# Staging the cross weights' halves over the probabilities' memory, with the small narrow loads moved behind them

## The diff under test

- The halves of stage 1 are staged in `probs`, the memory of the exponentials, in place of `ctx_t`. Those of stage 7 stay in `src_t`.
- The stores count on two semaphores, one for each stage. The first exponential waits for the stores of stage 1; the context's fifth piece (j = 4, the first that writes `src_t`) waits for those of stage 7. The context's first four pieces wait for none.
- The narrow loads leave SyncE's opening and become eight pieces of its planned program, due 6 us apart in the plan; the biases are put in order at the norm ahead of the first narrow stage, in place of the first `gate` piece.
- The splits are placed at the very front of the plan.
- Nearly all tables of due times, and the weights of the plan's durations (WEIGH), have other numbers. The diff shows some of them.

```diff
 SPLITS = [(s, g) for s in (1, 7) for g in range(H // 2)]
+NARROW_PARTS = 8
 AFTER = {
-    0: {"load": 3.2022, "stats": 0.748, "ln": 1.0684, "ctx": 0.0},
+    0: {"load": 0.0, "stats": 0.0, "ln": 3.2468, "ctx": 0.0},
...
 LAST_SUM_AFTER = {
-    0: 2.0412, 1: 0.657, 6: 5.6197, 7: 3.2455
+    0: 11.6425, 1: 0.8198, 6: 8.0657, 7: 2.3024
 }
 SCALE_AFTER = {
-    0: -1.2218, 1: -0.1542, 6: 9.1556, 7: -2.5453
+    0: -2.3713, 1: 7.4168, 6: 3.9759, 7: -0.7768
 }
...
 GAP = {
-    0: 1.8866, 1: 12.0862, 6: 2.5203, 7: 11.421, 3: 13.8912, 4: 32.8257, 9: 16.4101, 10: 12.3563
+    0: 7.674, 1: 12.0862, 6: 3.0622, 7: 11.5295, 3: 10.8088, 4: 26.1543, 9: 16.7035, 10: 11.8981
 }
...
+    for i in range(2):
+        put(-600.0 + i, "fetch", i)
     for i in range(len(SPLITS)):
-        put(2.0 + 6.0 * i, "split", i)
+        put(-590.0 + i, "split", i)
+    for i in range(NARROW_PARTS):
+        put(6.0 + 6.0 * i, "narrow", i)
     clock, units = 0.0, iter(UNITS)
...
@@ -573,7 +579,10 @@
             on("DVE", 0.4, *([("SP", ("pre", 1, u - u % 2 - 1, of_kind(1, "ctx")[-1]))] if u >= 2 else []))
         elif kind == "stats":
             first = ("first", s, u, m)
-            on("DVE", 0.8, what=first)
+            if (s, u, sub) == (3, 0, 3):
+                on("DVE", 1.4, ("SP", ("narrow", NARROW_PARTS - 1)), what=first)
+            else:
+                on("DVE", 0.8, what=first)
             on("POOL", 1.0, ("DVE", first))
             on("DVE", 1.25, ("POOL", one))
         elif kind == "ln":
...
@@ -600,7 +609,7 @@
             on("PE", 0.7, ("DVE", ("first", s, u, m)))
             on("DVE", 0.6, pe)
         elif kind == "fold":
-            on("PE", 0.6, *([("ACT", here(m - 1))] if j else []))
+            on("PE", 0.6, *([("ACT", here(m - 1))] if j else [("SP", ("narrow", NARROW_PARTS - 1))]))
             on("ACT", 0.8, pe)
             if j:
...
@@ -783,6 +794,8 @@
                     deps.append(("DVE", ("job", n, t.last_low)))
             self.part("PE", "scores", due, one, (0.45 if t.wide else 0.12) * tiles, deps, 0.25)
         deps = [("PE", ("scores", g - g % 2))]
+        if g == 0:
+            deps.append(("SP", ("split", len(SPLITS) // 2 - 1)))
         if g >= PROBS:
             deps += self.chunk_parts(g - PROBS)
         self.part("ACT", "exp", due, one, 0.58 if tiles == 2 else 0.38, deps)
@@ -823,9 +836,15 @@
         self.part("POOL", "scale", due, one, 0.75, [("DVE", ("job", un.n, un.t.sum_job)), ("ACT", ("close", un.n))])
 
     def split(self, due, one):
-        self.part("ACT", "split", due, one, 0.4, [])
+        self.part("ACT", "split", due, one, 0.4, [("SP", ("fetch", one[1] * 2 // len(SPLITS)))])
         self.part("DVE", "split", due, one, 0.55, [("ACT", one)])
         self.part("SP", "split", due, one, 0.6, [("DVE", one)], 4.0)
+
+    def fetch(self, due, one):
+        self.part("SP", "split", due, one, 0.6, [], (1.0, 4.0)[one[1]])
+
+    def narrow_weights(self, due, one):
+        self.part("SP", "narrow", due, one, 3.6 if one[1] < 4 else 1.9, [], 2.5)
 
     def expand(self, due, one):
         un = UNITS[one[1]]
@@ -1124,7 +1143,7 @@
 
         kv_in = {1: region[0:DC, N_MOD * P:N_MOD * P + H // 2 * 3 * P].rearrange("p (g k c) -> p g k c", k=3, c=P),
                  7: region[0:DC, 0:H // 2 * 2 * P].rearrange("p (g k c) -> p g k c", k=2, c=P)}
-        kv_out = {1: ctx_t[:, :, :, :].rearrange("p u l k -> p (u l k)")[:, 0:H * 3 * P]
+        kv_out = {1: probs[0:DC, :, :].bitcast(F16).rearrange("p g n -> p (g n)")[:, 0:H * 3 * P]
                   .rearrange("p (g k l c) -> p g k l c", k=3, l=2, c=P),
                   7: src_t[:, :, :, :].rearrange("p u l k -> p (u l k)")[:, 0:H * 2 * P]
                   .rearrange("p (g k l c) -> p g k l c", k=2, l=2, c=P)}
@@ -1167,7 +1186,7 @@
                  for z in range(NK_SLOTS)]
         ff_in = per_prelude("ff_in", lambda s, u: 32 * (s - 1 in FFN))
 
-        bias_ready = per_prelude("bias_ready", lambda s, u: int((s, u) == (1, 0)))
+        bias_ready = per_prelude("bias_ready", lambda s, u: int((s, u) == (3, 0)))
         x_in_done = per_prelude("x_in_done", lambda s, u: 32 * (s == 0 and u % 2 == 0))
         ctx_in_done = per_prelude("ctx_in_done", lambda s, u: 32 * (s == 0))
@@ -1194,7 +1213,9 @@
         ctx_high = per_prelude("ctx_high", lambda s, u: {0: 4, 1: 8}.get(s, 0))
         fold_high = per_prelude("fold_high", lambda s, u: int(u == 0 and s in NARROW and NARROW[s].cross))
         kv_loaded = [sem("kv_loaded1"), sem("kv_loaded7")]
-        kv_high, kv_low, kv_stored = sem("kv_high"), sem("kv_low"), sem("kv_stored")
+        kv_high, kv_low = sem("kv_high"), sem("kv_low")
+        kv_stored = [sem("kv_stored1"), sem("kv_stored7")]
+        N_STORED = 16 * (H // 2)
         const_in, narrow_in = sem("const_in"), sem("narrow_in")
         init_step, init_done = sem("init_step"), sem("init_done")
         cond_ready = sem("cond_ready")
@@ -1355,7 +1376,8 @@
 
                 src = blob[un.p, :, 0:sets * SQS].rearrange("p (s c) -> p s c", s=sets)
                 if un.t.cross and un.u == 0 and un.p == 0:
-                    wait((kv_stored, 16 * len(SPLITS)))
+                    for stored in kv_stored:
+                        wait((stored, N_STORED))
                 for k in range(sets):
                     sp.dma_start(to[:, k, W_Q:W_Q + P].rearrange("p (h c) -> p h c", h=2),
                                  src[:, k, SQ:SK].rearrange("p (h c) -> p h c", h=2)[:, :, 0:64])\
@@ -1369,7 +1391,7 @@
                 z, blob = un.wide_at % 2, a[f"wide{un.t.sub}"]
                 if un.t.cross:
                     if un.u == 0 and un.p == 0:
-                        wait((kv_stored, 16 * len(SPLITS)))
+                        wait((kv_stored[un.t.sub // 7], N_STORED))
                     sp.dma_start(v_split_of(un), kv_split[un.t.sub][un.p, :, 2 if un.t.rope else 1, :, :])\
                         .then_inc(v_in[z].sem, 16)
                     return
@@ -1395,12 +1417,39 @@
                 sp.wait_ge(*what)
                 sp.sem_inc(waited_sp, 1)
 
+            spread = a["narrow_w"].rearrange("p (n c) -> p n c", n=4)
+            by_head = spread.rearrange("(j r) n c -> j r n c", r=32)
+            biases = a["cols"].rearrange("(j r) c -> j r c", r=32)
+
+            def load_narrow(i):
+                if i < 4:
+                    for to, at in ((W_NQ, NQ), (W_NK, NK)):
+                        sp.dma_start(narrow_w[:, i, to, :].rearrange("p (h d) -> p h d", d=8),
+                                     spread[:, i, at:at + 4 * P].rearrange("p (h r) -> p h r", r=32)[:, :, 8:16])\
+                            .then_inc(narrow_in, 16)
+                    sp.dma_start(narrow_w[:, i, W_NV, :], spread[:, i, NV:NV + P]).then_inc(narrow_in, 16)
+                    r = R_VB + i
+                    p0, c0 = R_PARTS[r % 3], r // 3 * P
+                    sp.dma_start(narrow_b[:, 2, i:i + 1], a["rows"][p0:p0 + 1, c0:c0 + P].rearrange("o d -> d o"),
+                                 allow_slow_non_contiguous=True)\
+                        .then_inc(narrow_in, 16)
+                    return
+                g = i - 4
+                part = slice(32 * g, 32 * g + 32)
+                sp.dma_start(narrow_w[part, :, W_NO, :], by_head[:, 0:8, :, NO + g * P:NO + (g + 1) * P])\
+                    .then_inc(narrow_in, 16)
+                for to, at in ((0, C_QB), (1, C_KB)):
+                    sp.dma_start(bias_in[part, to, :], biases[:, 8:16, at:at + 16])\
+                        .then_inc(narrow_in, 16)
+
             def program():
                 for one in ORDER_OF["SP"]:
                     if one[0] == "split":
                         s, g = SPLITS[one[1]]
                         wait((kv_low, one[1] + 1))
-                        sp.dma_start(kv_split[s][g, :, :, :, :], kv_out[s][:, g, :, :, :]).then_inc(kv_stored, 16)
+                        sp.dma_start(kv_split[s][g, :, :, :, :], kv_out[s][:, g, :, :, :]).then_inc(kv_stored[s // 7], 16)
+                    elif one[0] == "narrow":
+                        load_narrow(one[1])
                     elif one[0] == "job":
                         un, j = UNITS[one[1]], one[2]
                         if un.wide_at + 2 < len(WIDES):
@@ -1465,27 +1514,6 @@
             sp.dma_start(kv_in[1][:, :, 1, :], a["wide1"][:, 0:DC, SKS:SO].rearrange("g p c -> p g c")).then_inc(kv_loaded[0], 16)
             sp.dma_start(kv_in[1][:, :, 2, :], a["wide1"][:, 0:DC, SV:SQS].rearrange("g p c -> p g c")).then_inc(kv_loaded[0], 16)
 
-            spread = a["narrow_w"].rearrange("p (n c) -> p n c", n=4)
-            by_head = spread.rearrange("(j r) n c -> j r n c", r=32)
-            biases = a["cols"].rearrange("(j r) c -> j r c", r=32)
-            for n in range(4):
-                for to, at in ((W_NQ, NQ), (W_NK, NK)):
-                    sp.dma_start(narrow_w[:, n, to, :].rearrange("p (h d) -> p h d", d=8),
```

(91 more changed lines are left out.)

## The program it belongs to

```python
x = x + attn(adaln(x, cond))               # self: stages 0, 3, 6, 9
x = x + attn(adaln(x, cond), context)      # cross: stages 1, 4, 7, 10
x = x + ffn(adaln(x, cond))                # 2, 5, 8, 11
# attn: softmax(q @ k.T * scale) @ v, heads joined, @ wo
# L0 (stages 0, 1): context = layer norm(context); rope on q and k
# L1 (3, 4), L2 (6, 7), L3 (9, 10): no rope; L3's self-attention: q, k = layer norm(heads of h)
```

## The kernel as it stood

| | before |
|---|---|
| time, median of 3 | 5847.98 us (5836.1 to 5848.56) |
| the profiled execution, its own time | 5833.79 us |
| its span | 5832.0 us |
| PE busy | 5350.8 us (92%) |
| DVE busy | 4342.4 us (74%) |
| ACT busy | 3384.2 us (58%) |
| POOL busy | 2536.5 us (43%) |
| chain that ended last | PE 62%, POOL 13%, DVE 12%, issue 7%, ACT 5% |

### Its profile

The page is one execution under the profiler, slowest core; times in us unless marked ns, Lnnn a source line. Parts: engine busy times, 40 slices in busy tenths (PEclk is TensorE's granted clock), DMA queues, the critical chain, the costliest instruction groups (busy, mean ns, idle before and its releaser), DMA issues.

```text
span 5832.0 us, 167205 instructions
## 1 busy us (share of the span) xinstructions
PE 5350.8 (92%) x66584; PEld 3092.5 (53%) x66584; DVE 4342.4 (74%) x6682; ACT 3384.2 (58%) x7674; POOL 2536.5 (43%) x2193
## 2 busy tenths in 40 slices
PE   6898999999999999999899999999989999999966
PEld 4554555645556455555555556555554645556442
DVE  5888776667888877576888886767688887767734
ACT  3455666565565566666455566666556556665634
POOL 2643534445344443545355344444434435354420
PEclk8999999999999999999999999999999999999976
DMA  4010010101101000010101101010110100101000
GB/s 106 11 38 19 15 31 12 37 12 37 24 12 49 13 26 18 18 30 12 48 14 28 31 13 35 12 32 16 28 31 14 38 19 15 29 9 38 10 17 6
DMA packets 282360, 145.88 MB, mean 25 GB/s; under 512 B 151517, under 2 KB 266813, under 8 KB 281470
## 3 DMA queue, kind: packets, MB, share of 16 engines
q1 hardware_dynamic: 281598, 135.17, 9.7%
HBM read 112.39 MB, written 3.01 MB: 20 GB/s over the span
## 4 chain that ended last, share of the span: by engine, by line
PE 62%; POOL 13%; DVE 12%; issue 7%; ACT 5%; SPq 1%; DMA 0%; POOLq 0%; DVEq 0%; ACTq 0%
PE ring L1595 44%; PE o_acc L1595 17%; POOL weight_sum L1571 12%; DVE max_part L2454 4%; ACT probs L2092 3%; DVE xn L2210 1%; DVE o_inv L2478 1%; DVE raw L2433 1%; DVE raw_sin L2420 1%; POOL hn_rstd L1551 1%; DVE region L2403 1%; PE ring L1713 0%; ACT region L1941 0%; PE ring L1721 0%; DVE raw L2429 0%
## 5 line engine op out<-in xcount | busy, mean ns | idle before, releaser
L2092 ACT ACTIVATE probs<-ring 128x512 f32<-128x512 f32 (+1 forms) x4096 | 2088.2, 571 | 1233.7 <-PE ring L1595 1213.6
L2454 DVE TENSOR_REDUCE max_part<-ring 128x2 f32<-128x800 f32 (+2 forms) x2304 | 2267.2, 1011 | 670.2 <-PE ring L1595 659.1
L1571 POOL TENSOR_TENSOR weight_sum<-weight_sum,probs 128x512 f32<-128x512 f32 (+1 forms) x1408 | 1813.7, 1288 | 229.2 <-ACT probs L2092 90.1
L1571 POOL TENSOR_TENSOR weight_sum<-probs 128x512 f32<-128x512 f32 x256 | 332.9, 1300 | 2052.1 <-ACT probs L2092 1587.1
L1595 PE MATMUL o_acc<-probs,region 128*64 128x256 f32 (+1 forms) x6656 | 903.2, 392 | 0.4 <-ACT probs L2092 0.2
L1595 PE MATMUL ring<-qop,region 64*128 64x256 f16 x9984 | 781.5, 271 | 23.8 <-DVE max_part L2454 8.8
L1595 PEld LDWEIGHTS ring<-qop,region 64*128 64x128 f16 x9984 | 452.3, 95 | 243.5 <-issue 131.6
L1595 PEld LDWEIGHTS o_acc<-probs,region 128*64 128x64 f32 (+1 forms) x6656 | 414.6, 137 | 278.1 <-issue 131.2
L1595 PE MATMUL ring<-shift_q,shift_k 64*128 64x256 f16 (+1 forms) x3840 | 529.7, 270 | 0.0
L2478 DVE RECIPROCAL o_inv<-ring 128x256 f32<-128x256 f32 x256 | 447.4, 1749 | 81.5 <-PE ring L1595 79.6
L1595 PE MATMUL o_acc<-probs,x_nv 128*32 128x256 f32 x6656 | 481.8, 406 | 23.7 <-ACT probs L2092 22.2
(11 more groups left out here) (191 smaller groups left out, 6780.5 us busy)
## 6 DMA issues: line engine op xcount, KB each, us to landing
stage<-in_wide SPq DMA_DIRECT2D x448, 64.0 KB, 2.0
nk<-x_nk SPq DMA_DIRECT2D x768, 25.0 KB
wo_stage<-in_wide SPq DMA_DIRECT2D x32, 512.0 KB, 4.0
ff_w<-in_ff_w SPq DMA_DIRECT2D x48, 256.0 KB, 3.1
stage<-in_wide SPq DMA_DIRECT2D x64, 128.0 KB, 2.6
v_stage<-in_wide SPq DMA_DIRECT2D x128, 64.0 KB, 1.9
ff_w<-in_ff_w SPq DMA_DIRECT2D x16, 512.0 KB, 3.7
v_stage<-kv_split SPq DMA_DIRECT2D x128, 48.0 KB, 1.8
```

The costliest lines, as they stand in the source:

```text
L1571: pool.tensor_tensor(total, before, probs[0:rows_, (un.chunk + k) % PROBS, :], ALU.add)\
L2092: act.activation(to, src, ACT.Exp, scale=t.scale).then_inc(exp_done.sem, 1)
L2454: dve.tensor_reduce(dst, src, AX.X, ALU.max).then_inc(*release(one))
```

## A guess before measuring

TensorE was taken to pace most of the span, with the start bound by SyncE's queue and any delay there carried through. 5848 - 23 + 3 - 2 - 2 gave about 5824 us, range 5800 to 5845.

## Measured

New time over old: 0.9975, so close to no change.

| | before | after |
|---|---|---|
| median, same chip | 5841.24 us (20 runs) | 5824.94 us (20 runs) |
| ratio, 95% interval | | 0.9975 (0.9965 to 0.9984) |
| span of the profiled execution | 5832.0 us | 5834.1 us |
| PE busy in it | 5350.8 us | 5368.6 us |

The two profiled executions don't show the gain: that of before is shorter than its median (5833.79 us), that of after longer than its own (5835.89 us). The 20 executions of after spread with the granted clock of TensorE: the shortest took 5811.41 us at a mean of 0.964, the longest 5839.23 us at 0.958. A straight line through the 20 pairs has 4.4 us for each 0.001 of mean clock.

A forecast was written before the change was run, and what follows sets the result against it.

The forecast's parts named there:

- this chain: At the start: SyncE's narrow loads delay stage 7's weights to 48.41 us, hence splits, stores, context copy and first projection (63.58).
- the 21 forecast: SyncE's queue at the start: about 21 us of narrow issues (48.41 less 27.4) leave the chain.
- 23 us forecast: First unit's projection at the start: 23 us earlier, taken between 18 us and some 25 us.
- The charge of 3 us: After the start: displaced narrow loads compete with the second units' weight loads, adding 3 us.
- put at zero, plus or minus 15 us: All stages: the new due times touch them, unpriced by any row; net effect zero, plus or minus 15 us.
- The 2 us for a warmer start: TensorE at the start: its warmer start may return 1 or 2 us, entered as 2 us off.
- the 2 us for copies beside the projection: First unit at the start: its projection runs beside finished copies, 2 us off.
- The rival, bubbles in every pair of stages and 5860 us: TensorE, 32 stage pairs: refitted order opens bubbles of 1 us or more each, ending near 5860 us; slower had chance 0.11.

The follow-up runs named there:

- change, second: The change itself run once more, with nothing altered, against the kernel before: 5818.93 us, ratio 0.9971 (0.9958 to 0.9984).

## Looking back

### Why the prediction was right, and which of its steps were off

**The main cause: the order of issues in SyncE's queue.** In the kernel before, the small narrow loads took 27 us of that queue ahead of the weights of stage 7, which ScalarE's next work waited for. These went out at 48.41 us. In the change they go out at 26.23 us, as soon as their memory is free, and let the first projection start at 41.94 us instead of 63.58. With only the narrow loads put back ahead of them the first projection fell back to 63.70 us and the kernel took 5844.98 us, ratio 1.0011 to the kernel before (0.9971 and 0.9975 for the change in two series). With the loads moved and the stage 1 halves back in the context's memory it took 5823.33 us (0.9966), and with the loads moved and all due times as before 5818.44 us (0.996). The prediction named this chain. The load waits for the matmuls on the modulation weights and not for the finished modulation, so 22 us of queue went and not the 21 forecast. What wasn't tried is the move by itself in the kernel before: every kernel that gained also has the splits at the very front of the plan.

The Trainium skill's page "DMA: Bandwidth & Descriptors", section "Anatomy of one DMA — SWDGE (gpsimd) path", says that a semaphore wait happens on the issuing sequencer, ahead of the dispatch. The trace of the change agrees: SyncE issued nothing from 20.77 us until the weights of stage 7 went out at 26.23 us, 0.1 us after TensorE's last matmul on the modulation weights, and the narrow loads behind them followed at 27.17 us.

**The size at the start: 23 us forecast, 21.6 us measured.** The 23 us were taken between two branches: 18 us if the first projection stayed behind GpSimd's work on the context, 25 us if it passed it. It passed it (GpSimd was done at 48.15 us), and that branch gave 21.6 us and not 25. TensorE waited 4.82 us for VectorE, which did the context's statistics between the projection's input and the context's low halves.

**Is it carried to the end?** For the most part. From each trace I took the moments at which ScalarE has copied out a wide unit's result, and in between the time at half clock (1.2 GHz of 2.4). "Old tables, new start" is the change with all due times and plan weights as before. Each pair is stretch us / half-clock us:

| stretch ends at (before, us) | before | old tables, new start | change, first | change, second |
|---|---|---|---|---|
| 80.6 | 80.6 / 30.7 | 65.8 / 6.8 | 59.9 / 0.0 | 60.6 / 3.4 |
| 369.8 | 289.2 / 30.7 | 286.9 / 27.3 | 292.3 / 37.5 | 284.1 / 23.9 |
| 742.9 | 373.1 / 34.1 | 369.0 / 23.9 | 368.2 / 23.9 | 368.0 / 23.9 |
| 1420.2 (from 1067.7) | 352.5 / 23.9 | 358.7 / 37.5 | 359.1 / 41.0 | 352.3 / 23.9 |
| 2822.6 (from 2477.8) | 344.8 / 6.8 | 345.2 / 6.8 | 345.1 / 6.8 | 345.3 / 6.8 |
| 3874.3 (from 3556.3) | 318.0 / 0.0 | 318.0 / 0.0 | 323.0 / 10.2 | 322.9 / 10.2 |
| 5590.5 (from 5279.8) | 310.8 / 0.0 | 310.8 / 0.0 | 312.1 / 0.0 | 311.9 / 0.0 |
| 5809.6 (last narrow unit) | 219.0 / 163.0 | 220.5 / 171.3 | 228.1 / 194.0 | 225.8 / 187.6 |

Where the half-clock time is equal, the stretches agree within about a microsecond, whatever the tables (345.2, 345.1, 345.3 us against 344.8). Where they differ, so does the half-clock time. In the first profile of the change the lead of 20.7 us shrank to 8.6 us by 5590 us; in its second profile it was 27.2 us at the same place. The orders were the same, so the difference between the two was the clock in one execution and not the change.

**The charge of 3 us for the narrow loads' collision with the second units' weights was the wrong term for this order.** With these loads moved out of the way altogether the kernel took 5820.76 us beside 5818.93 us for the change (ratios 0.9977 and 0.9971, intervals overlapping), and the first three wide units closed no earlier than in the change's second profile (61.4, 67.9 and 74.1 us against 60.6, 67.1 and 73.3). The loads do collide in the queue, but what they delay isn't what TensorE waits for there. It hangs on the order: with the due times of before, SyncE issued the next wide weights at 56.47 us, directly behind a narrow piece, TensorE waited 4.58 us for them, and the first unit closed at 65.8 us.

**The due times: put at zero, plus or minus 15 us.** The new tables alone, with the old start, gave 0.9997 (0.9987 to 1.0007), so zero was right for the sum. It was a guess, as no row priced it, and it isn't zero everywhere. Six profiles have the new tables: two of the change, one each of it with the narrow loads put back, with them still later, and with the stage 1 halves put back, and one of the new tables alone. Two have the old ones: the kernel before, and the new start with the old tables. Three places differ between the groups:

- The start: with the new start the first unit closes at 59.9 to 62.7 us with the new tables where the loads are moved, and at 65.8 with the old ones.
- The stretch that ends at 3874.3 us: 318.0 us and none of it at half clock in both profiles with the old tables, 321.4 to 326.8 us with 6.8 to 20.5 us at half clock in all six with the new ones. The same 6.8 us at half clock stands in all six some 250 us into the stretch, and the unit that it falls in takes 44.3 or 44.4 us instead of 41.3.
- The end: 225.4 to 228.1 us in all six, 219.0 and 220.5 us in the two. It is the last narrow cross stage's first unit.

Busy time by stretch for the end, from the end of the maxima to that unit's close (columns: the stretch and its length, busy us and instructions of PE, PEld, DVE, ACT and POOL, granted clock, DMA share, GB/s). Before, then the old tables with the new start:

```profile
5704.00:5724.00 20.00, 15.20 (x202) 6.01 (x198) 11.20 (x13) 15.42 (x35) 0.00 (x0) 0.90 0.02 4
```

```profile
5687.00:5707.00 20.00, 15.04 (x202) 6.02 (x200) 10.63 (x12) 15.44 (x34) 0.00 (x0) 0.92 0.03 5
```

and with the new tables, first the change (second profile), then the new tables alone:

```profile
5676.00:5702.00 26.00, 22.24 (x206) 7.38 (x206) 11.47 (x13) 15.29 (x34) 0.00 (x0) 0.53 0.01 2
```

```profile
5703.00:5729.00 26.00, 22.46 (x202) 7.29 (x202) 10.66 (x12) 14.70 (x33) 0.00 (x0) 0.50 0.01 3
```

Some 202 matmuls take 15.2 us at a clock of 0.90 and 22.5 us at 0.50. In the 19 us ahead of it, with maxima on VectorE, all four are at 0.50 with TensorE busy 11.3 to 11.5 us; then the old order gets the full clock back and the new one doesn't. Which detail of the order does it wasn't tried. Nor is it settled whether the refit costs anything in all: new start with old tables stood at 0.996, with new tables at 0.9975 and 0.9971, and the intervals overlap. The profiles point to a small cost: some 5 us won at the start, some 11 us lost in the stretch to 3874 us and at the end.

**The time and the gain.** 5824 us was forecast and 5824.94 us measured. That closeness is luck in part, as the gain of 24 us was too large: 0.9975 is 14.6 us of 5841.24, with an interval of 9 to 20. The forecast started from the median of three runs, 5847.98 us, and 20 runs have it at 5841.24. The 2 us for a warmer start and the 2 us for copies beside the projection aren't seen apart from the clock's spread. The term that most likely took the rest is the due times, put at zero: the 5 us and 6 us lost late are of the missing size, and the new start with the due times of before gained 20.8 us. That isn't shown, as the intervals overlap. The rival, bubbles in every pair of stages and 5860 us, didn't come: the stretches of equal clock are equally long within about a microsecond.

### What to carry to other kernels

In this kernel, whose order is fixed when it is built, some 21 us won at the start came out as 15 to 21 us of time, so the first 60 us deserve a look even in 5800. Read the issuing queue there as one reads an engine: many small loads of 0.4 to 4.3 us of issue each, needed only much later (here the arranged biases at 371 us), belong behind the one load that the next work waits for. Where single executions differ by more than the change is worth, compare stretches of equal clock, and don't take a wait of 2 or 3 us in one profile for a cause before a second profile has it too.

### What the runs showed of the hardware

- The time of an execution goes with its mean granted clock: in the 20 executions of the change 27.8 us lie between 0.964 and 0.958, and the line has 4.4 us for 0.001. A mean lower by 0.001 is 11.7 us at half clock in 5826 us, so a microsecond at half clock comes with about 0.38 us. In two series of the kernel before (23 and 21 executions) it has 2.4 and 3.1 us for 0.001, or 0.20 and 0.27; the means are given to 0.001 only, which flattens such a line. The Trainium skill's page "TensorE: Matmul & The Clock Gate", section "HAM oscillation — how this bites in real kernels", puts the extra time at half of the throttled time. This kernel pays less in all three series. That TensorE isn't what ends last in all of that time (it has 62% of the chain that ended last) would be a reason, but no run here isolates it.
- The clock differs between executions with the same instructions: the stretch that ends at 1420.2 us in the table had 41.0 us at half clock in one profile of the change and 23.9 in the other, and was 6.8 us longer.
- The order of instructions can move the clock as well: the same 6.8 us at half clock, some 250 us into the stretch that ends at 3874.3 us, stood in all six profiles with the new tables and in neither with the old ones.
- The landing of a small load varies: the value weights issued at 64.54 us held TensorE until 68.60 in one execution; in the other, issued at 63.94, they held nothing at 66.49.
